# Moving the last stores of four stages into the stages behind them, in a fused two-block attention kernel

## The diff under test

- The last stores of four stages (queries, keys and values, attention 0, the feed-forward stage) are skipped there and issued in the following stage. The queries' four follow the last key weights; the keys' ten and the values' two are issued one for each of the first twelve attention units; the last `x1` store opens the feed-forward stage; the last `v1` store comes just before the wait for that stage's outputs.
- Buffers are moved so that the sources of these stores stay untouched until they have landed; waits for them are put where their memory or their data are next used.
- The first context columns are loaded in the query stage, once the last rows of `x` are normalised.
- In `attention0` the wait for the first shift rows moves from the load of unit 8 to opening step -6, behind that load; the load of the output bias moves from step -15 to -3. In the key stage `unit_keys(1)` no longer waits for the last key stores.

```diff
@@ project_q
+        e.cin, = placed(nc, 0, ("kv_cin", [P, NC, 2 * P], F32))
+        e.q_late = out
             def store(g, s, i):
+                if isinstance(g, int) and g == G - 1:
+                    return
                 sp.wait_ge(qlo, done(NC * g + NC - 1))
...
+            def first_context(s):
+                if s == 0:
+                    sp.wait_ge(normed, done(B - 1))
+                    sp.dma_start(e.cin[:], e.i["ctxT"].rearrange("(c p) t -> p c t", p=P)[:, :, 0:2 * P]).then_inc(e.c_in, 16)
+
-            staggered(sp, G, 2, [(2, load), (0, store)], started=(load,))
+            staggered(sp, G, 2, [(None, first_context), (2, load), (0, store)], started=(load,))
@@ project_kv
             def store_k(g, s, i):
+                if isinstance(g, int) and g == G - 1:
+                    return
...
             def store_v(g, s, i):
+                if isinstance(g, int) and g == G - 1:
+                    return
...
-            load(0, 0, 0)
             for r in range(RAW, NC):
                 wk.load(sp, r)
+            for n in range(4):
+                b, part = n // 2, n % 2
+                sp.dma_start(e.q0[B - 2 + b][:, part, :],
+                             e.q_late[1 - part][:, 1, b].rearrange("p o t -> p (o t)").bitcast(F32)).then_inc(e.q_out[1], 16)
             sp.wait_ge(wk.folded, NC)
...
                     unit_keys(0)
+                    unit_keys(1)
                     sp.wait_ge(clo, done(G - 1))
                     unit_queries(1)
-
-            def last_keys(s):
-                if s == 1:
-                    sp.wait_ge(k_out, 160 * G + START)
-                    unit_keys(1)
...
                 wk.split_hi(act, r)
+            for k in range(2):
+                act.wait_ge(e.q_out[k], 64 * (B // 4) + START)
@@ ffn0_project1
             def store_v(t, s, i):
+                if isinstance(t, int) and t == B - 1:
+                    return
...
+            sp.dma_start(e.x1[B - 1], e.x1_late).then_inc(e.x1_out[1], 16)
             for k in range(2):
                 sp.wait_ge(e.x1_out[k], 16 * (B // 2 - 1) + START)
@@ attention0
             for k in range(2):
                 sp.wait_ge(e.q_out[k], 64 * (B // 4) + START)
-                sp.wait_ge(e.v_out[k], 16 * (B // 2 - 1) + START)
...
-                if isinstance(u, int) and u == NU:
-                    sp.wait_ge(shift_in[0], 16)
                 sp.wait_ge(st_done, done(u - 13))
...
+                if s == 0:
+                    sp.wait_ge(e.k_out, 160 * i + 192 + START)
                 sp.dma_start(ks[slot][:].rearrange("p s t -> p (s t)").bitcast(F32),
...
             def store(u, s, i):
+                if isinstance(u, int) and u == N - 1:
+                    return
...
             def others(s):
-                if s == -15:
+                if s == -3:
                     sp.dma_start(gbias[:], e.i["bo0"].partition_broadcast(P)).then_inc(bias_in, 16)
-                if s == -12:
-                    for k in range(2):
-                        sp.wait_ge(e.v_out[k], 16 * (B // 2) + START)
-
-            staggered(sp, N, 16, [(0, store), (16, load_half), (14, load_values), (6, load_x)], opening=others)
+                if s == -6:
+                    sp.wait_ge(shift_in[0], 16)
+
+            late_keys = [(b, j, r) for b in range(2) for j, r in K_ROWS]
+
+            def late_stores(u, s, i):
+                if not isinstance(i, int) or i > 0:
+                    return
+                if s < 2:
+                    sp.dma_start(e.v0[B - 2 + s], e.v_late[:, s, :]).then_inc(e.k_out, 16)
+                elif s < 12:
+                    b, j, r = late_keys[s - 2]
+                    src = e.k_late[j % 2][4 * r.start:4 * r.stop, b].rearrange("p o t -> p (o t)")
+                    sp.dma_start(e.k0[B - 2 + b][r, j, :], src.bitcast(F32)).then_inc(e.k_out, 16)
+
+            staggered(sp, N, 16, [(0, store), (16, load_half), (14, load_values), (6, load_x), (0, late_stores)],
+                      opening=others, first_out=True)
...
             def gated_bias(s):
-                if s == -4:
+                if s == -1:
@@ attend1_select_ffn1
                 if s == -15:
+                    sp.dma_start(e.v1[B - 1].rearrange("(c p) o -> p c o", p=P), e.v1_late).then_inc(e.f0_out[3], 16)
                     for k in range(8):
                         sp.wait_ge(e.f0_out[k], 16 * (B // 2) + START)
```

More of the change, by code:

```diff
@@ L50 @@
 START = 32
+TOP = 229248
 def done(t):
@@ L280, in project_q @@
         sb, ps, sem = scope(nc, ctx)
+        e.cin, = placed(nc, 0, ("kv_cin", [P, NC, 2 * P], F32))
+        e.c_in = later(e, nc, "kv_c_in")
         ln = Norm(nc, ctx, "qln")
@@ L493, in project_kv @@
         KB = 1024
-        q1, q0, _, k0, _, wo_raw, e.wo_hi, _, _, k1 = placed(
+        q1, q0, _, k0, _, wo_raw, e.wo_hi, _, _, _, k1 = placed(
             nc, 0, ("a0_q_second", [P, 16, P], F32R), ("a0_q_first", [P, 16, P], F32R), ("a0_gap1", [P, 2 * KB], F32),
@@ L497, in project_kv @@
             ("wo_hi", [P, NC, D], F32R), ("a0_gap3", [P, 8 * KB], F32), ("a0_gap4", [P, 8 * KB], F32),
-            ("a0_k_second", [P, 16, P], F32R))
+            ("a0_gap5", [P, 2752], F32), ("a0_k_second", [P, 16, P], F32R))
         e.q_first, e.k_first = [q0, q1], [k0, k1]
@@ L502, in project_kv @@
         e.first_in = [later(e, nc, f"a0_first_in{k}") for k in range(2)]
-        cin = sb("kv_cin", [P, NC, 2 * P])
+        sb("kv_cin_hold", [P, NC, 2 * P])
+        cin, c_in = e.cin, e.c_in
         ct = [sb("kv_ct_hi", [P, 2, NC, 2 * P], F32R), sb("kv_ct_lo", [P, 2, NC, 2 * P], F32R)]
@@ L511, in project_kv @@
         k_hi = raw[:, 2:4, :].rearrange("p b (o t) -> p b o t", o=NC).bitcast(F32R)
-        c_in = sem("kv_c_in"); chi = sem("kv_chi"); clo = sem("kv_clo"); mm = sem("kv_mm")
+        e.k_late, e.v_late = (k_lo, k_hi), vout
+        chi = sem("kv_chi"); clo = sem("kv_clo"); mm = sem("kv_mm")
         khi = sem("kv_khi"); klo = sem("kv_klo"); vmm = sem("kv_vmm"); vdone = sem("kv_vdone")
@@ L584, in output_weights @@
                         sp.dma_start(wo_raw[:, r, :], e.i["WoT0"][r * P:(r + 1) * P, :]).then_inc(wo_in[r], 16)
-            staggered(sp, G, 2, [(2, load), (None, first_units), (None, output_weights), (0, store_k), (None, last_keys), (0, store_v)],
+            staggered(sp, G, 2, [(2, load), (None, first_units), (None, output_weights), (0, store_k), (0, store_v)],
                       started=(load,))
@@ L787, in ffn0_project1 @@
         qk_out = [[later(e, nc, f"p1_{c}_out{k}") for k in range(2)] for c in "qk"]
+        e.v1_late = vout[:, 1]
         e.f0_out = [*x_out, *v_out, *qk_out[0], *qk_out[1]]
@@ L937, in _ @@
             turned_hi(0, 0, 0)
+            act.wait_ge(e.x1_out[1], 16 * (B // 2) + START)
             for r in range(2, NC):
@@ L1010, in attention0 @@
         w = [e.wo_hi, e.wo_lo]
-        vraw = sb("a0_vraw", [P, D])
         gbias = sb("wo_gbias", [P, D])
@@ L1028, in attention0 @@
         xt = [sb("wo_xt_hi", [P, 2, P], F32R), sb("wo_xt_lo", [P, 2, P], F32R)]
+        vraw = sb("a0_vraw", [P, D])
         mark = sb("a0_mark", [P, 1])
@@ L1041, in attention0 @@
         x_in = [sem(f"wo_x_in{k}") for k in range(2)]; based = sem("wo_based"); summed = sem("wo_summed")
+        e.x1_late = xin[:, 1, :]
         out_sem = e.x1_out = [later(e, nc, f"wo_out{k}") for k in range(2)]
@@ L1979, in program @@
             e.raw = sb("raw", [P, RAW, D])
-            e.fold = sb("fold", [P, NC, P])
+            e.fold, = placed(nc, TOP - 4 * D - 33664, ("fold", [P, NC, P], F32))
             e.bqf = sb("bqf", [P, NC]); e.bkf = sb("bkf", [P, NC]); e.bvf = sb("bvf", [P, D])
```

## The computation

```python
# x, ctx: [16, 128, 1024]; heads of 16 x 4 "superposed" parts
def L0_xattn(q, k, v):                       # q = layernorm(x), k = v = ctx
    qh, kh, vh = (interfere(proj(t)) for t in (q, k, v))   # x W^T + b, then + 0.1 amp * x @ interference
    weights = softmax(einsum('bhqdm,bhkdm->bhqkm', qh, kh) / sqrt(dk), axis=3)
    out = einsum('bhqkm,bhkdm->bhqdm', weights, vh)
    return merge(out) @ Wo.T + bo
x = x + tanh(g_xattn[0]) * L0_xattn(layernorm(x), ctx, ctx)
x = x + tanh(g_ffn[0])   * L0_ffn(layernorm(x))        # W x + bias + sum_e w_e B_e A_e x
x = x + tanh(g_xattn[1]) * L1_xattn(layernorm(x), ctx) # windowed attention over 1024 channels, window 16
x = x + tanh(g_ffn[1])   * L1_ffn(layernorm(x))        # dense layer with rows and columns masked by clusters
```

## Where the time went without the edit

| | |
|---|---|
| time, 3 runs | 2036.63, 2040.53, 2040.85 us; median 2040.53 |
| the profiled execution | 2033.26 us, span 2031.0 us |
| TensorE busy | 1941.6 us, 96% |
| VectorE, ScalarE, GpSimd busy | 1071.9, 682.7, 359.9 us |
| DMA moved | 328.66 MB, mean 162 GB/s |
| TensorE idle before the key stage, attention 0, the first feed-forward layer, attention 1 | 5.0, 4.6, 2.3, 9.7 us |

### Its profile

How to read it: one execution, slowest core, us unless ns; L and a number is a source line. 1 busy time by engine, 2 the same in 40 slices (tenths; PEclk the granted TensorE clock), 3 DMA queues, 4 the chain that set the end, 5 groups by cost and what they waited for, 6 DMA issues and landing times. The chain is left out here.

```text
span 2031.0 us, 50121 instructions
## 1 busy us (share of the span) xinstructions
PE 1941.6 (96%) x20126; PEld 1576.2 (78%) x20126; DVE 1071.9 (53%) x1867; ACT 682.7 (34%) x1153; POOL 359.9 (18%) x332
## 2 busy tenths in 40 slices
PE   7999999999997999999999899999699999999998
PEld 7999899999996777777777477777467777767887
DVE  6444331221115555555555465554578888874446
ACT  3222221111102434444444211111266666765211
POOL 0000000000002101111110300000356666651000
PEclk9999999999997999999999999999799999999999
DMA  5332445333258444554552435544664444433444
GB/s 202 125 125 104 146 152 188 134 143 123 102 186 339 189 184 160 228 189 170 212 208 94 162 141 183 185 183 163 193 192 145 144 127 149 147 106 124 145 136 143
DMA packets 149432, 328.66 MB, mean 162 GB/s; under 512 B 56432, under 2 KB 82672, under 8 KB 141104
## 3 DMA queue, kind: packets, MB, share of 16 engines
q1 hardware_dynamic: 147056, 325.98, 45.1%
q10 hardware_dynamic: 2240, 0.67, 0.1%
HBM read 200.25 MB, written 125.83 MB: 161 GB/s over the span
## 5 line engine op out<-in xcount | busy, mean ns | idle before, releaser
L1209 ACT ACTIVATE a_pt<-a_st_bank 128x1024 f32<-128x1024 f32 x128 | 131.3, 1025 | 265.2 <-PE a_st_bank L1256 265.2
L1545 POOL TENSOR_TENSOR a_sm<-a_sm,a_nmax 113x1024 f32<-113x1024 f32 x84 | 159.8, 1909 | 89.2 <-DVE a_nmax L1598 89.2
L1155 DVE TENSOR_REDUCE a_nmax<-a_s_bank 128x8 f32<-128x1024 f32 x124 | 151.7, 1223 | 18.4 <-PE a_s_bank L1244 11.9
L225 PE MATMUL q_qb<-q_xt_hi,wq_hi 128*128 128x256 f32 x512 | 145.5, 284 | 0.0
L225 PE MATMUL kv_banks<-kv_ct_hi,wk_hi 128*128 128x256 f32 x512 | 145.5, 284 | 0.0
L225 PE MATMUL kv_banks<-kv_ct_hi,wk_lo 128*128 128x256 f32 x512 | 144.9, 283 | 0.0
L225 PE MATMUL q_qb<-q_xt_hi,wq_lo 128*128 128x256 f32 x512 | 144.9, 283 | 0.0
L225 PE MATMUL kv_banks<-kv_ct_lo,wk_hi 128*128 128x256 f32 x512 | 144.9, 283 | 0.0
L225 PE MATMUL q_qb<-q_xt_lo,wq_hi 128*128 128x256 f32 x512 | 144.8, 283 | 0.0
L1838 PE MATMUL a_s_bank<-a_ks,a_qs 64*49 64x256 f32 x1344 | 96.4, 402 | 21.4 <-DMA a_ks<-k 9.7
L1592 DVE TENSOR_TENSOR a_sm<-a_s_bank,a_band 113x1024 f32<-113x1024 f32 x84 | 102.7, 1223 | 21.5 <-PE a_s_bank L1838 19.1
(11 more groups left out here) (228 smaller groups left out, 4584.1 us busy)
## 6 DMA issues: line engine op xcount, KB each, us to landing
k<-raw SPq DMA_DIRECT2D x32, 512.0 KB, 4.6
a_qs<-q SPq DMA_DIRECT2D x16, 1024.0 KB, 5.3
a_ks<-k SPq DMA_DIRECT2D x16, 1024.0 KB, 7.0
a_vraw<-v SPq DMA_DIRECT2D x32, 304.0 KB
q_xin<-in_x SPq DMA_DIRECT2D x16, 512.0 KB, 5.9
q<-q_out_lo SPq DMA_DIRECT2D x16, 512.0 KB, 3.9
q<-q_out_hi SPq DMA_DIRECT2D x16, 512.0 KB, 4.7
kv_cin<-in_ctxT SPq DMA_DIRECT2D x8, 1024.0 KB, 5.5
```

The source lines that it names most:

```text
L225: m = pe.matmul(out, a(x, c), b(y, c), start=(i + j == 0), stop=(len(terms) * j + i == n - 1))
L1155: dve.tensor_reduce(to, scores[:].rearrange("p b (h x) -> p b h x", h=4), X, ALU.max, negate=True).then_inc(maxed, 1)
L1209: act.activation(pt[:, s % 2], st_bank[:].rearrange("p b (h x) -> p (b h) x", h=4), ACT.Exp).then_inc(expd, 1)
L1545: pool.tensor_tensor(sm[live, k], sm[live, k], nmax[live, k, :].unsqueeze(2).to_broadcast([LIVE, 16, KEYS]), ALU.add).then_inc(shifted, 1)
```

## Timing with the edit

The edit hardly moved the run time (-0.35%).

The changed kernel takes 2029.95 us, the median of 11 runs (2021.42 to 2035.98), against 2037.00 us of the kernel before, also 11 runs (2034.59 to 2040.85). The ratio is 0.9965, with a 95% interval of 0.9952 to 0.9977: about 7 us faster.

A forecast was written before the change was run, and what follows sets the result against it. TensorE, busy 96% of the span, was taken to bound the kernel, with gains only at stage borders. Terms 4.3 + 7.7 + 0.6 gave about 12 to 13 us, taken as 11: 2029.5 us, range 2021 to 2037.

The forecast's parts named there:

- Query border: Query stage to key stage: 3.3 us of pause go with four stores moved, plus about 1 us of slow-clock start.
- Attention's border: Key stage to attention: wait for key stores, key load and two value stores lie between; about 3.2 us go.
- The early loads: Attention's opening: third query and key halves go out at the opening, so TensorE's 2.51 us wait for them goes, 2.5 us.
- the clock, 2 us: Behind the pause before attention: the clock of 0.50 loses 3.5 us in one stretch; 2 us of it counted back.
- the rate that the forecast used: Behind attention's pause: 103 matmuls in 12 us at clock 0.50 where full clock does 145, 3.5 us lost.
- The later borders: The two borders after attention's opening: each loses one store's issue, 0.3 us apiece.
- The strongest way to the other side: Attention: late stores delay shift rows, TensorE stalls at three groups of four units, 2046 us; slower by over 0.2%: 0.05.

## Afterwards

### Why the prediction was right in the end and wrong on the way

The change made the kernel 7 us faster (ratio 0.9965, 0.9952 to 0.9977), and the main cause is the border between the query stage and the key stage. There the sync engine issued four stores before the next stage could begin, 5.03 us of TensorE pause, and the clock fell to 0.50 behind it. With the stores behind the key weights' loads the pause is 1.36 us, the clock stays at 1.00, and the folding of the key weights (128 matmuls) takes 14.56 us instead of 16.93. This part alone took 0.9963 of the time before (0.9950 to 0.9976); the whole change without it took 0.9995 (0.9985 to 1.0005).

*Query border, forecast 4.3 us* (3.3 us of pause for the four stores' issue, 1 us of slow clock). Right in mechanism, a little small. The pause lost 3.7 us and the key stage about 1.0 on average (390.6 us in three profiles with the pause, 389.6 in five without): 4.7 us. The folding alone gained more, but part went to a longer wait for the first value weights, 1.6 us against 0.9: their loads are issued when the folding ends in both kernels, and take 0.7 us longer to be used, with the four stores issued 3 to 7 us before them. That the stores delay them is not shown by a run of its own. By time the part is worth 4.7 to 7.5 us (left out: 4.7 by the medians, 6 by the ratios; alone: 7 and 7.5), with about 3 us of uncertainty, so the profiles' 4.7 is within what the times allow.

*Attention's border, forecast 3.2 us.* The pause did lose 3.4 us. The forecast counted the wait for the key stores, the key load and the two value stores together and did not say which of them held the border. With the ten key and two value stores issued at the end of the key stage again, the pause was still only 1.70 us. What had held the border was that the sync engine waited, 10.4 us, for the key stores to land before it loaded the second key half and issued the value stores; dropping that wait is 2.9 of the 3.4 us.

*The early loads, forecast 2.5 us, and the clock, 2 us.* This is the step that failed. It took "TensorE waits 2.51 us for them" (the third query and key halves) and let the whole wait go, with nothing in its place. The wait went, and others came: the output bias was now loaded last of the opening loads, VectorE stood 3.26 us for it and TensorE 2.75 us behind VectorE, and the waits for shift rows grew from 0.6 us to 2.1. In the first 100 us of attention the waits of TensorE that differ between the two kernels add up to about 7 us in the changed one and about 6 in the one before. The clock came out nearer to the forecast. After a pause of only 1.2 to 1.7 us it was full for 2 to 4 us and then fell, with TensorE idle between the first units, but the half clock lasted 24 to 27 us in place of 31 to 33. At the rate that the forecast used, 3.5 us lost in 12 (from two stretches of different work), that is an estimated 1 to 3 us. Little of it reached the end of the stage: attention 0 took 498.3 us on average in three profiles with the old opening and 498.0 in five with the new, or 497.1 in the three of the five that did not meet the half clock a second time. Loading the bias early again removed VectorE's wait and took 0.9946 of the time before (0.9933 to 0.9960), but its profile shows attention no shorter; what the bias costs stays open.

*The later borders, forecast 0.3 us each.* The border before attention 1 lost 0.3 us on average (9.7 to 9.4). The feed-forward border lost 0.5 us, and more than that came back: with the last `x1` store issued in front of the first row load, TensorE waited 1.6 to 2.3 us for the normalised rows, and 0.5 or less with the store left in attention. Whether the rows' load waits behind the store, or ScalarE, which in the changed kernel waits for that store to land, is not separated. The stage was 311.7 us on average in four profiles with the late store and 310.3 in four without; one of these, at 308.8 us, is the only one of the eight that did not meet the half clock there. By time the store was too small to show (0.9959 with it put back, 0.9945 to 0.9973). The half clock that struck this stage in the changed kernel's profile does not need the change: in a second profile of the kernel before it came as well.

*The sum.* The forecast's terms come to 12 to 13 us, of which I took 11. The parts behind the query border have -3.4 us at attention's border, -0.3 in attention, -0.5 and +1.4 at the feed-forward stage and -0.3 at the border before attention 1, together about -3 by the profiles, -8 with the query border's 4.7; by time all of them without the query part are worth 1 us by the ratio (0.9995, that is from 3 us faster to 1 us slower) and 2.3 by the medians. The forecast 2029.5 us met the measured 2029.95 partly by luck: the gain was 7 us and not 11, but further runs put the median before at 2037.00 instead of 2040.53 us.

*The strongest way to the other side*, late stores delaying the shift rows at each of three groups of units and a kernel of 2046 us, came only in small. The first wait for shift rows lies ahead of the late stores, and was 2.0 us with the key and value stores not in attention at all. A second one, 1.0 to 1.4 us some 70 us into attention, stands in the four profiles with late stores in attention and in none of the four without. In the changed kernel the DMA engines were busy 0.99 of the 7.4 us before that wait ended; without the late stores 0.71 in the same stretch, and TensorE did not wait. The Trainium skill, in DMA: Bandwidth & Descriptors, section Issuing engines are not separate DMA queues, says that transfers issued from different engines share the same 16 DMA engines. This second wait agrees with it, since ScalarE issues the shift rows and the sync engine the stores.

### What to carry to other kernels

At a stage border, count what the sync engine must still issue or wait for before the next stage may begin, and what the clock does behind the pause; moving four DMA issues away from one border gave more than all else together. Ask of a border first whether the wait or the issue holds it: here dropping one wait took 2.9 us off a pause, and moving twelve stores another 0.5 us, of which nothing showed in the time. When a wait goes at the head of a pipeline, list what was loaded behind it and who reads that in order, because the next late load becomes the new wait.

### What the runs showed of the hardware that was not expected

The same code met the half clock or not from one execution to the next. In the first profile of the kernel before, the second 16 low-rank products took 7.13 us at a clock of 1.00; in the second profile 8.83 us, with 0.61 in the 4 us from 1146 us. The Trainium skill, in TensorE: Matmul & The Clock Gate, section What's actually happening, says that how many matmuls run slow at a kernel's start varies from run to run of the same kernel. It speaks of the start; these two profiles show such a difference in the middle of a kernel. The changed kernel's eleven runs spread over 14.6 us, and the mean clock listed with them goes from 0.986 for the fastest to 0.981 for the slowest.

A pause of 1.36 us left the clock at 1.00 where TensorE then worked without a break, in all five profiles that have it. A pause of 1.2 to 1.7 us was followed by a fall to 0.50 within 4 us, also in five of five, where TensorE stood idle 0.87 and 0.47 us between the first units (numbers of the changed kernel).
